# Keys of tile 0 first, earlier growth of the down coefficients, and a new order of the first loads and queries

## The edit

Six edits in one kernel. The first loads come in another order: the output weights, the router and the gates go behind the loads of tile 2, the context tile and key/value weights of tile 0 ahead of its rows, and tile 0's x comes in two pieces. TensorE makes the keys of tile 0 in a bank of their own ahead of its queries, and its values behind them; VectorE starts tile 0's scores once the keys are copied, and adds the guard of the first norm after them. TensorE makes the queries of tiles 1 to 3 directly behind their keys and values. GpSimd grows the up coefficients ahead of tile 0's first root. GpSimd grows the down coefficients behind the last value product and ahead of the first gather, through other buffers; the routing's one-hot tables move into the free part of another buffer for that. ScalarE takes the tanh of the gates after the folding copies.

```diff
-        PLACE = x2[:, after_rt:after_rt + T * 2 * NT].rearrange("p (t n) -> p t n", t=T)
+        PLACE = flatA[:, 2048:2048 + T * 2 * NT].rearrange("p (t n) -> p t n", t=T)
...
             sp.dma_start(WQ0[:, :, :], wq0.rearrange("(k p) n -> p k n", p=P)).then_inc(wq_in, 16)
-            load_turned(0, 0)
+            sp.dma_start(CTX[:, 0, :, :], ctxT[:, 0:P].rearrange("(k p) t -> p k t", p=P)).then_inc(w_in, 16)
             sp.dma_start(WKV0[:, :, :], wkv0.rearrange("(k p) n -> p k n", p=P)).then_inc(w_in, 16)
-            sp.dma_start(X[:, 0, :], x[0:P, :]).then_inc(tile_in[0], 16)
+            sp.dma_start(XT[0], xT[:, 0:P].rearrange("(k p) t -> p k t", p=P)).then_inc(tile_in[0], 16)
+            for h in range(2):
+                rows = slice(h * P // 2, (h + 1) * P // 2)
+                sp.dma_start(X[rows, 0, :], x[rows, :]).then_inc(tile_in[0], 16)
             load_tile(0, 1)
-            for w, src in ((WO0, wo0), (WG, wg)):
-                sp.dma_start(w[:, :, :], src.rearrange("(k p) n -> p k n", p=P)).then_inc(wg_in, 16)
-            sp.dma_start(GATE[:, :], gates.partition_broadcast(P)).then_inc(wg_in, 16)
             sp.dma_start(COEF[0][:, 0:NCOEF], uplow).then_inc(coef_in[0], 16)
             for w, src in ((WK1, wk1), (WV1, wv1), (WQ1, wq1), (WO1, wo1)):
                 sp.dma_start(w[:, :, :], src.rearrange("(k p) n -> p k n", p=P)).then_inc(c_in, 16)
             sp.dma_start(COLS[:, :], cols).then_inc(c_in, 16)
             load_tile(1, 0)
+            for w, src in ((WO0, wo0), (WG, wg)):
+                sp.dma_start(w[:, :, :], src.rearrange("(k p) n -> p k n", p=P)).then_inc(wg_in, 16)
+            sp.dma_start(GATE[:, :], gates.partition_broadcast(P)).then_inc(wg_in, 16)
             sp.dma_start(WET[:, :, :], weT.rearrange("(c p) d -> p c d", p=P)).then_inc(we_in, 16)
...
                 if (t0 := of(0)) is not None and first(t0, 1):
+                    grown_up()
                     first_root(t0)
-                    grown_up()
...
             sweep_a(gp, step)
-            second_root(T - 1)
+            gp.wait_ge(coef_in[1], 16)
+            v = COEF[1][:, 0:16]
+            for k in reversed(range(LOW - 1)):
+                if k == 0:
+                    second_root(T - 1)
+                w = (KV[:, 0, :] if k % 2 else EC)[:, 0:1024 >> k]
+                grow_down(k, v, w)
+                v = w
+            settle()
+            gp.nop().then_inc(e_down, 1)
...
             fetch(0)
             fetch(1)
-            bufs = [EB[:, 0, :], None, EC]
...
-            gp.wait_ge(coef_in[1], 16)
-            v = COEF[1][:, 0:16]
-            for k in reversed(range(LOW - 1)):
-                w = bufs[0 if k % 2 else 2][:, 0:1024 >> k]
-                grow_down(k, v, w)
-                v = w
-            settle()
-            gp.nop().then_inc(e_down, 1)
             fetch(2)
...
                     product(PB[5][:, 0:D], lambda k: rounded(ONES[:, :]), lambda k: WQ0[:, k, :], KD,
-                            s["wq_mean"])
+                            s["early_ps"])
+                    pe.wait_ge(w_in, 32)
+                    product(PB[6][:, 0:D], lambda k: CTX[:, 0, k, :], lambda k: WKV0[:, k, 0:D], KD, s["early_ps"])
                     pe.wait_ge(s["wq_ready"], 1)
                     queries(t0)
-                    pe.wait_ge(w_in, 16)
-                if t0 is not None:
+                    product(PB[4][:, D:2 * D], lambda k: CTX[:, 0, k, :], lambda k: WKV0[:, k, D:2 * D], KD,
+                            s["kv_done"])
+                elif t0 is not None:
                     n = num(t0)
                     pe.wait_ge(tile_in[t0[1]], 48 * t0[0] + 48)
-                    if not first(t0, 1):
-                        pe.wait_ge(s["kv_sb"], n)
+                    pe.wait_ge(s["kv_sb"], n)
                     product(PB[4][:, :], lambda k: CTX[:, t0[1], k, :], lambda k: WKV0[:, k, :], KD,
                             s["kv_done"])
-                    if first(t0, 2) and not first(t0, 1):
+                    if t4 is None:
+                        queries(t0)
+                    if first(t0, 2):
                         pair_products()
                 if t4 is not None:
                     down_rows(t4)
                 if t3 is not None:
                     normal_rows(t3)
-                if t0 is not None and not first(t0, 1):
+                if t0 is not None and t4 is not None:
                     queries(t0)
...
                 if t0 is not None:
                     n = num(t0)
+                    if first(t0, 1):
+                        act.wait_ge(s["early_ps"], 2)
+                        act.activation(KV[:, 0, 0:D], PB[6][:, 0:D], ACT.Copy).then_inc(early_sb, 1)
...
-                    act.activation(KV[:, t0[1], :], PB[4][:, :], ACT.Copy).then_inc(s["kv_sb"], 1)
+                    at = slice(D if first(t0, 1) else 0, 2 * D)
+                    act.activation(KV[:, t0[1], at], PB[4][:, at], ACT.Copy).then_inc(s["kv_sb"], 1)
                     if first(t0, 1):
                         row_sums(t0)
-                        act.wait_ge(wg_in, 48)
-                        act.activation(TG[:, :], GATE[:, :], ACT.Tanh).then_inc(tanh_s, 1)
...
                     fold_up()
+                    act.wait_ge(wg_in, 48)
+                    act.activation(TG[:, :], GATE[:, :], ACT.Tanh).then_inc(early_sb, 1)
...
                 dve.wait_ge(s["q_done"], n + 1)
-                dve.wait_ge(s["kv_sb"], n + 1)
+                if first(t1, 1):
+                    dve.wait_ge(early_sb, 1)
+                else:
+                    dve.wait_ge(s["kv_sb"], n + 1)
...
                 if t1 is not None:
                     scores(t1)
+                    if first(t1, 1):
+                        guarded_first(t1)
...
-                if t0 is not None:
+                if t0 is not None and not first(t0, 1):
                     guarded_first(t0)
```

More of the change, by code:

```diff
@@ L179, in build @@
         EC = x2[:, KF * W1P:KF * W1P + F]
-        after_rt = KF * W1P
-        PLACE = x2[:, after_rt:after_rt + T * 2 * NT].rearrange("p (t n) -> p t n", t=T)
-        after_place = after_rt + T * 2 * NT
-        TOPS = x2[:, after_place:after_place + T * (NT + 1)].rearrange("p (t n) -> p t n", t=T)
+        PLACE = flatA[:, 2048:2048 + T * 2 * NT].rearrange("p (t n) -> p t n", t=T)
+        after_place = 2048 + T * 2 * NT
+        TOPS = flatA[:, after_place:after_place + T * (NT + 1)].rearrange("p (t n) -> p t n", t=T)
         HERE = flatV[:, KF * D:KF * D + T * P].rearrange("p (t m) -> p t m", t=T)
@@ L194, in build @@
         XSTL = [v.rearrange("p (k t) -> p k t", k=KD) for v in (x2[:, 14 * D:15 * D], x2[:, 15 * D:16 * D])]
-        assert after_place + T * (NT + 1) <= 13 * D
+        assert KF * W1P + F <= 13 * D
         TMPZ = EB[:, 1, :].rearrange("p (a d) -> p a d", a=4)
@@ L268, in build @@
         exact = sem("exact")
-        tanh_s = sem("tanh_s")
+        early_sb = sem("early_sb")
         names = """qk_prod scores rowmax shifted exp_done sums a_ready av_read ln1_mean ln1_var ln1_eps
-        ln1_rstd wq_mean wq_ready ln2_stats ln2_agg ln2_eps ln2_rstd xn2_ready x1_ready q_done
+        ln1_rstd early_ps wq_ready ln2_stats ln2_agg ln2_eps ln2_rstd xn2_ready x1_ready q_done
         kv_done kv_sb x2T_done x2T_sb aT_done aT_sb o_done gate_done lg_sb
@@ L632, in step, with grow_down @@
                             gp.wait_ge(s["xn2_ready"], 3 * (T - 1))
-            sweep_a(gp, step)
-            second_root(T - 1)
+            def grow_down(k, src, dst):
+                h = 64 >> k
+                cf = COEF[1][:, 16 * (h - 1):16 * (2 * h - 1)].rearrange("p (h o) -> p h o", o=2)
+                v = spread(src.rearrange("p (h o) -> p h o", o=1), 2, 2)
+                settle()
+                run(gp.tensor_tensor(dst.rearrange("p (h o) -> p h o", o=2), cf, v, ALU.mult))
+            sweep_a(gp, step)
+            gp.wait_ge(coef_in[1], 16)
[6 more added lines that the diff above has]
+                v = w
+            settle()
+            gp.nop().then_inc(e_down, 1)
             def fetch(n):
@@ L649, in _ @@
             fetch(1)
-            bufs = [EB[:, 0, :], None, EC]
[L654 to L658, removed]
-                settle()
-                run(gp.tensor_tensor(dst.rearrange("p (h o) -> p h o", o=2), cf, v, ALU.mult))
             def high(n, m, width, stage, at):
@@ L1633, in add_attended @@
                 if first(t3, 1):
-                    dve.wait_ge(tanh_s, 1)
+                    dve.wait_ge(early_sb, 2)
                 dve.scalar_tensor_tensor(X[:, n3, :], PB[5][:, 0:D], TG[:, 0:1], X[:, n3, :],
@@ L1899, in _ @@
                 dve.tensor_copy(f32r(v[:, :]), v[:, :]).then_inc(exact, 1)
-            dve.wait_ge(s["wq_mean"], 1)
+            dve.wait_ge(s["early_ps"], 1)
             dve.scalar_tensor_tensor(WQ0[:, :, :], spread(PB[5][:, 0:D].rearrange("p (o d) -> p o d", o=1), 1, KD),
```

## The program it belongs to

```
x = x + tanh(g_xattn[0]) * L0_xattn(layernorm(x), ctx)   # 16 heads of 16; softmax over the 16x16 of each row
x = x + tanh(g_ffn[0])   * L0_ffn(layernorm(x))          # shared geglu + the geglu of the argmax expert
x = x + tanh(g_xattn[1]) * L1_xattn(ctx, ctx, layernorm(x))
x = x + tanh(g_ffn[1])   * L1_ffn(layernorm(x))          # expand, butterfly up, gelu, butterfly down, contract

def L0_xattn(x, context):
    Q, K, V = x @ Wq.T, context @ Wk.T, context @ Wv.T   # each split in heads, as (i, h)
    qk = einsum('blih,bljh->blij', Q, K) / sqrt(16)
    return einsum('blij,bljh->blih', softmax(qk), V) ... @ Wo.T
```

## Baseline

| | before |
|---|---|
| median of 3 runs | 742.47 us (741.07 to 743.64) |
| time of the profiled execution | 742.7 us |
| its span | 740.9 us |
| granted TensorE clock, mean | 0.979 |
| PE busy | 688.1 us, 93% |
| DVE busy | 619.9 us, 84% |
| ACT busy | 411.1 us, 55% |
| POOL busy | 426.9 us, 58% |

### Its profile

How to read it: one execution, slowest core, us unless ns; L and a number is a source line. 1 busy time by engine, 2 the same in 40 slices (tenths; PEclk the granted TensorE clock), 3 DMA queues, 4 the chain that set the end, 5 groups by cost and what they waited for, 6 DMA issues and landing times.

```text
span 740.9 us, 12939 instructions
## 1 busy us (share of the span) xinstructions
PE 688.1 (93%) x4381; PEld 590.0 (80%) x4381; DVE 619.9 (84%) x911; ACT 411.1 (55%) x760; POOL 426.9 (58%) x304
## 2 busy tenths in 40 slices
PE   5739999999999899999999999999967899999998
PEld 4518888888888888577778888888856899989988
DVE  3888999999999846699999999999877867687654
ACT  2324554545545411457867778887533575456653
POOL 3898999999999950413999776669031301220000
PEclk9969999999999999999999999999989999999999
DMA  9501100011155211424155516010010101000000
GB/s 279 224 6 34 49 29 28 28 47 38 29 174 227 69 29 44 133 90 183 36 199 199 199 42 237 29 29 16 17 35 15 51 22 58 30 29 8 8 15 29
DMA packets 28642, 56.43 MB, mean 76 GB/s; under 512 B 3408, under 2 KB 24656, under 8 KB 27440
## 3 DMA queue, kind: packets, MB, share of 16 engines
q1 hardware_dynamic: 23408, 47.64, 18.2%
q0 software_dynamic: 1872, 5.11, 2.5%
q10 hardware_dynamic: 3312, 3.02, 1.2%
HBM read 48.55 MB, written 7.21 MB: 75 GB/s over the span
## 4 chain that ended last, share of the span: by engine, by line
PE 64%; DVE 12%; POOL 8%; issue 6%; ACT 5%; DMA 3%; SPq 1%; DVEq 0%; ACTq 0%; POOLq 0%
PE bank L742 29%; PE bank L751 20%; PE bank L1004 8%; PE bank L759 4%; POOL PRODV L624 4%; POOL PRODV L626 2%; DVE SLOT_r L2004 2%; DVE PRODV_r L2004 2%; DVE STC L2092 1%; ACT L1516 1%; DMA XS<-normal_rows,INV 1%; DMA COLS<-cols 1%; DVE bank L1625 1%; ACT XS L1516 1%; DVE NM L2142 1%
## 5 line engine op out<-in xcount | busy, mean ns | idle before, releaser
L624 POOL TENSOR_TENSOR PRODV<-SHARED 128x2048 f32<-128x2048 f32 x32 | 144.5, 4516 | 10.5 <-DVE bank L1697 5.6
L742 PE MATMUL bank<-ROWS,SLOT 128*128 128x128 f32 x1024 | 122.1, 278 | 0.4
L742 PEld LDWEIGHTS bank<-ROWS,SLOT 128*128 128x128 f32 x1024 | 117.5, 193 | 2.9 <-ACT G L1241 2.8
L718 POOL TENSOR_TENSOR RS<-VE,MHALF 128x2 f32<-128x2 f32 x16 | 13.1, 818 | 151.5 <-DVE VE L2099 151.5
L1616 DVE TENSOR_TENSOR PRODQ<-bank,SHARED 128x4096 f32<-128x4096 f32 x16 | 70.8, 4423 | 6.9 <-PE bank L742 6.1
L626 POOL TENSOR_TENSOR PRODV<-PRODV 128x1024 f32<-128x1024 f32 x32 | 74.8, 2339 | 2.5
L1625 DVE TENSOR_REDUCE bank<-PRODQ 128x256 f32<-128x4096 f32 x16 | 70.7, 4419 | 0.1
L641 POOL DMA_INDIRECT XS<-normal_rows,INV x23 | 29.0, 1260 | 65.1 <-PE bank L759 43.3
L2004 DVE TENSOR_TENSOR PRODQ_r<-SLOT,ROWS_r 128x1024 fp32r<-128x1024 f32 x44 | 62.2, 1445 | 0.0
L742 PE MATMUL bank<-SLOT,HA 128*128 128x256 f32 x256 | 60.1, 389 | 1.8 <-DVE HA L1811 1.8
L742 PEld LDWEIGHTS bank<-SLOT,HA 128*128 128x128 f32 x256 | 48.5, 194 | 15.6 <-DVE HA L1811 9.2
(11 more groups left out here) (286 smaller groups left out, 1919.7 us busy)
## 6 DMA issues: line engine op xcount, KB each, us to landing
SLOT<-wexp SPq DMA_DIRECT2D x9, 3072.0 KB, 11.9
ROWS<-xT SPq DMA_DIRECT2D x16, 128.0 KB, 2.2
SHARED<-ctxT SPq DMA_DIRECT2D x16, 128.0 KB, 2.3
X<-x SPq DMA_DIRECT2D x16, 128.0 KB, 2.5
normal_rows<-ROWS SPq DMA_DIRECT2D x16, 128.0 KB, 1.7
WET<-ctxT SPq DMA_DIRECT2D x4, 512.0 KB, 8.2
out<-X SPq DMA_DIRECT2D x16, 128.0 KB, 1.7
expert_rows<-YS ACTq DMA_DIRECT2D x12, 128.0 KB, 1.7
```

The lines of the kernel that those rows point to most:

```text
L624: gp.tensor_tensor(o, pr, v, ALU.mult).then_inc(s["av_prod"], 1)
L742: last = pe.matmul(dst, lhs(k), rhs(k), start=(k == 0), stop=(k == chunks - 1))
```

## On the chip

New time over old: 0.9961, so close to no change.

| | before | after |
|---|---|---|
| median of 21 runs | 741.19 us (740.54 to 745.34) | 739.03 us (734.72 to 741.87) |
| ratio to the runs before, 95% interval | | 0.9961 (0.9947 to 0.9976) |
| span of the profiled execution | 740.9 us | 738.0 us |
| granted TensorE clock, mean | 0.979 | 0.984 |

What follows compares the result with a forecast made beforehand. The prediction took TensorE to bound the attention stage once the pipeline is full, with a chain in the head. Its terms, 1.2 + 1.1 + 0.35 = 2.65 us, taken from 742.5 gave 739.8 us, range 737.2 to 742.2.

Steps and rivals of the forecast that it cites:

- 1.2 in the head: Start of the attention stage: bias columns land earlier, so tile 0's exponential and GpSimd's early value products follow; 1.2 us.
- 1.1 from the order of the queries: Attention stage, tile 3: its four query products leave the path of 40 products that took 6.54 us; 1.1 us.
- 0.35 from the growth: Before the first gather: down-coefficient growth fills GpSimd's idle time, so the third gather leaves earlier; TensorE's wait, 0.35 us.
- The starting time: The kernel's time before the change, from which the forecast subtracted its gains: 742.5 us.
- the bias columns land earlier: Head: with three loads no longer ahead of them, the columns should land 1.0 to 1.5 us earlier.
- the early scores are off the path: Head: VectorE's first score product starts about 3 us earlier, alone gaining nothing, as tile 0's exponential awaits the pair products.
- the stages behind keep the head's gain: Stages after the head: bound by TensorE, they should keep the gain of all three terms, 2.65 us.
- The way to the other side: Head: late expansion and shared-expert weights hold ScalarE in folding copies; kernel ends at 744.8 us; slower by over 0.3%: 0.07.

## Review

### Why the prediction was right in its total and wrong in its steps

The forecast was 2.65 us in three terms: 1.2 in the head, 1.1 from the order of the queries, 0.35 from the growth. Measured were 2.9 us by the ratio (0.9961, interval 0.9947 to 0.9976), 2.2 by the medians. The total came out by luck: one term was too large and two too small. The starting time was high as well, 742.5 us from three runs where 21 runs gave 741.19.

**The main cause of the outcome is two gains, of 1.5 to 2.15 and of up to about 2 us, less what the queries cost.** The first is the start of the GpSimd chain: with the clock held by throw-away products in both kernels, the first value product starts at 21.33 us in the changed kernel and at 23.48 in the old one, 2.15 us. A third kernel, with the new head and the growth late, started it at 21.95, 1.5 us. The second is the early growth: with the clock full in stage A's last down product, the fourth gathered tile is turned 26.6 us after the first gather with the growth early (four traces, 26.57 to 26.63) and 28.8 to 29.9 with it late (three traces; a fourth has 30.6, with the clock fallen in between). Where the clock falls in the down product, the second gain is nothing, so the two come to less over many executions than in such traces.

About 1.5 us of the gain stands between executions of the same granted clock (738.9 us for 740.4 to 740.5, all at 0.984). The rest goes with the clock: the changed kernel's 21 executions averaged 0.9832, those of the old kernel in three later series 0.981 to 0.982. Whether the change itself makes the falls rarer isn't shown.

**Head: 1.2 us was too small, and one step of it false.** The forecast had the bias columns land earlier because three loads no longer stand ahead of them; they did, at 15.96 us for 17.56. It also said that the early scores are off the path. They are so only while the columns are late. With the three loads moved and the scores left late, the pair products were done at 19.81 us, yet the first value product started at 23.55, behind scores that were ready at 22.9. With the scores early and the loads put back, it started at 25.77, behind columns that landed at 18.65. Two chains end at the exponential of tile 0. The loads alone were worth 0.8 us there against the old trace and nothing against the old kernel with the clock held (23.55 for 23.48), the early scores alone nothing, and both together 1.5 to 2.15. That the stages behind keep the head's gain held: from the first value product to the first gather every trace has 273.6 to 275.2 us, whether the head ended at 21.2 or at 25.8. The trace after shows 3.19, since in the trace before TensorE's clock had fallen to 1.2 GHz under the pair products (6.11 us for 4.52). That the other 1 us was the clock's is seen in the kernel before with the clock held: 23.48 for 24.35.

**Queries: 1.1 us was false, the term is zero or a loss of 0.6 us.** The forecast took the four query products of tile 3 off the path at their full-clock price. They stood in TensorE's wait for ScalarE's copy of the turned rows, and ran at 1.2 GHz (1.91 us for the four, where the forecast had 1.11). Without them, in the changed kernel, TensorE pauses for 0.48 us, and its clock rose late: 36 products took 7.33 us, where 40 had taken 6.54. The clock was back at full level 5.3 to 7.7 us after the flip ahead of them in the five traces with the new order, and 3.6 to 5.0 us after it in the six with the old. From the first value product to the first gather the kernels with the new order took 274.66 us on average, those with the old 274.04. With the queries alone put back, the kernel took 738.15 us in the median, against 739.03. That the pause is what keeps the clock down goes with all eleven traces but was only argued: with the queries in front the 32 shared products behind them took 4.16 to 4.85 us in six traces, with the pause 5.41 to 6.53 in five, and from the flip ahead of the burst to the end of these products it is 7.07 to 7.75 us with the queries in between and 7.45 to 8.57 without. No run filled that pause with other products.

**Growth: the 0.35 us was mis-sized, 0 or 2.2 us and more.** The forecast read the wait of the third flip, 0.35 us, as the whole worth, as the growth was "otherwise hidden". It was hidden by a clock that had fallen: the last down product of stage A took 5.39 us in place of 3.70, and the flips behind it came so late that nearly all of the growth fitted in. Where the clock had fallen, the growth's place made no difference at the fourth flip (27.86 and 27.87 us late, 27.81 early). Where it was full, the late growth cost 2.2 us or more. In the kernel with only the growth put back, its last step took 3.00 us for 2.13 beside VectorE's splits, the third gather was issued 9.50 us after the first one (3.88 with the growth early) and ran beside a 3 MB load, and the flip waited 2.21 us for it. The growth moved alone made the kernel before 0.18% faster (0.04 to 0.33). With the growth put back the changed kernel took 743.74 us in the median against 739.03 (0.57% by the ratios), and with the clock held in the head 740.72 against 738.33 (0.39%).

**The way to the other side didn't happen.** The expansion weights loaded behind the moved loads kept TensorE waiting 0.23 us at most in the traces read, and ScalarE was through the folding copies at 26.7 us.

**What stays open.** By the ratios, putting the growth back cost 4.2 us in the changed kernel, 3.8 with the queries in their old place and 2.9 with the clock held in the head, where the stretch in the traces shows 2.2, 2.2 and 3.3; moving it alone in the old kernel won 1.3. The excess of the first two goes with the clock: the executions with the growth back averaged 0.9805 for 0.9832, and 0.9804 for 0.9829. Why a kernel should meet more falls than another wasn't shown. The head's two edits without the growth and the queries didn't show in the time (741.60 us, between 1.5 us faster and 2.0 slower than the old kernel). From the fourth flip to the end, the same instructions took 411.1 to 415.1 us from trace to trace. A stretch at the lower clock near 545 us is a part of that: the three traces where it lasted 6.8 us have 414.6 to 415.1, the others 411.1 to 415.0. The move of the up coefficients, the halved load of x and the later tanh weren't tried by themselves.

### What to carry to other kernels

Where two chains meet at one instruction, the profile's chain names only the one that came last; look up when the other's result was ready, since it bounds what shortening the first can bring. A small wait in one trace is not what the work behind it costs: see first what hid the rest of that work, and ask whether it will still be there (here it was a lower clock under the matmuls before). Small products that stand in a pause of TensorE may cost nothing there, as the four queries of tile 3 did, so price them by what stands behind them and not by their own time. And where executions of one kernel spread by more than the effect, set their granted clocks beside their times before two medians are compared.

### What the runs showed of the hardware

**VectorE and GpSimd slow each other.** Beside the growth of 1,024 elements VectorE's two splits of 1,024 took 1.45 and 3.15 us, against 1.22 us each without it, and GpSimd's step took 3.00 us, against 2.13 with VectorE idle beside it in the changed kernel. Which engine started first decided which was slowed. In the old kernel GpSimd's step started first (303.86 us, VectorE's split at 304.67): it took its 2.13 us, and the split took 2.41. With the growth put back VectorE's first split started first (303.96, the step at 304.40), and the step was the one slowed. The Trainium skill, "SBUF — State Buffer", section "Who interferes with whom", states that a VectorE instruction with two SBUF inputs contends with a GpSimd instruction that reads SBUF. The trace agrees: the splits read two SBUF operands and the growth step reads SBUF, while ScalarE's copies of the weights, two in 2.00 us, took the same time in all three kernels.

**A small gather beside a large load lands late, on either side of it.** From its issue to its flip the third gather took 9.15 us when issued 1.44 us behind a 3 MB load (growth put back), and 8.71 when issued 0.68 us ahead of it (old kernel). The first gather, with only the second behind it, took 3.1.

**The clock's falls aren't settled by the length of a pause.** It fell to 0.50 in the pair products after a pause of 2.03 us in the kernel with the growth put back, and stayed at 1.00 after one of 3.40 us in the kernel with the queries put back. The Trainium skill, "TensorE: Matmul & The Clock Gate", section "What's actually happening", says that the gate's watching doesn't start anew with the kernel, so the same kernel can warm up differently from run to run. The spread of one kernel's runs (734.72 to 741.87 us, at mean clocks of 0.981 to 0.986) and the falls that come and go between traces of the same stretch agree with that. With nine throw-away products in the pauses it stayed at 1.00 in the head in both traces that had them, with twelve in the third; without them it stayed so in three of eight.
